# Delayed shift transposes, a reordered prologue, GpSimd for the second LayerNorm, and P.V over 512 queries in a causal attention and expert layer

### Which function is being tuned?

```python
mod = (silu(c) @ wmod).reshape(1, 6, 1, -1)
sa, ca, ga, sb, cb, gb = (mod[:, i] for i in range(6))
ga = (2 * (ga >= 0) - 1) * maximum(abs(ga), 0.25)          # gb alike
h = layernorm(x) * (1 + ca) + sa
q, k, v = to_heads(split(h @ W_qkv, 3))
attn = softmax(q @ k.T / sqrt(16) + alibi_bias + causal_mask)
x = x + ga * ((attn @ v) @ W_o)
h = layernorm(x) * (1 + cb) + sb
scores = softmax(h @ G)
w = scores kept for the top 2 of 8 experts, 0 for the others
gated = silu(h @ gate_w) * (h @ up_w)
out = sum_e w * (gated @ down_w) + sum_e w * ((h @ lora_A) @ lora_B)
x = x + gb * out
```

### What does the change do?

Six things change. P.V takes all columns of a chunk's block in one matmul (`MIX_PARTS = 1`) where it took them in two halves in successive slots. A turn's shift transpose is put two slots behind its last scan (`SHIFT_DELAY`). The prologue ends with tile 1's transposes: its Q and K products are interleaved with the scans of turn 0, its V products, the second pair of modulation columns and the gates move into slots beside the attention, tile 0's gathers come in three parts (pairs 0-1, 2-3, 4-7) instead of two, and ScalarE's queue issues some of the DMAs. The wait for the folded weights moves from the first exponential to the output of turn 4. Four matmuls on zeros run at the start. GpSimd applies the second LayerNorm, which VectorE did. Several buffers are laid over others, since the exponentials now start before the gates are done.

```diff
-LEAD = 8
+LEAD, LEAD_IN = 8, 4
-MIX_LAG = 3
+MIX_PARTS, MIX_LAG = 1, 3
+SHIFT_DELAY = 2
...
 def mix_blocks(t, j, half):
+    if MIX_PARTS == 1:
+        return [(kb, TOK * sub, col, w) for kb, sub, col, w in chunk_blocks(t, j)]
     cut = 2 * TOK if chunk_width(t, j) == TILE else TOK
...
-PROJECTION_AT, PROJECTION_STEP = {2: 4, 3: slots_before(8) + 2}, 2
+PROJECTION_AT, PROJECTION_STEP = {2: 8, 3: slots_before(8) + 2}, 2
+COLUMNS_AT = 1
+COLD = 4
+EARLY = 5
...
 def prologue():
-    steps = [("ln stats", 0, 0), ("rstd1", 0, 0), ("columns", 0, 0), ("ln apply", 0, 0)]
+    steps = [("ln stats", 0, 0), ("rstd1", 0, 0), ("ln apply", 0, 0), ("columns", 0, 0)]
     for c in range(CH):
         steps += [("tr", 0, c), ("modulate", 0, c)]
-    steps += [("ln stats", 1, 0), ("rstd1", 1, 0)]
-    for j in range(2 * CH):
+    for j in range(CH):
         steps += [("qk", 0, j), ("split", 0, j), ("store", 0, j)]
-    steps += [("gather q", 0, 0), ("gather k", 0, 0), ("gather q", 0, 1), ("gather k", 0, 1)]
-    for b in range(2):
-        steps += [("v", 0, b), ("v out", 0, b)]
-    steps += [("ln apply", 1, 0)]
+    steps += [("ln stats", 1, 0), ("rstd1", 1, 0), ("v", 0, 0), ("v out", 0, 0), ("gather q", 0, 0), ("gather k", 0, 0),
+              ("v", 0, 1), ("v out", 0, 1), ("gather q", 0, 1), ("gather k", 0, 1)]
+    for j in range(CH, 2 * CH):
+        steps += [("qk", 0, j), ("split", 0, j), ("store", 0, j)]
+    steps += [("ln apply", 1, 0), ("clear", 0, 0)]
     for c in range(CH):
         steps += [("tr", 1, c), ("modulate", 1, c)]
-    for j in range(2 * CH):
-        steps += [("qk", 1, j), ("split", 1, j), ("store", 1, j)]
-    for b in range(2):
-        steps += [("v", 1, b), ("v out", 1, b)]
-    steps += [("columns", 1, 0), ("gates", 0, 0)]
+    steps += [("gather q", 0, 2), ("gather k", 0, 2)]
     return steps
...
-                waiting.append(turn)
+                waiting.append([turn, SHIFT_DELAY if turn else 0])
...
-        if waiting:
-            turn = waiting.pop(0)
+        if waiting and waiting[0][1]:
+            waiting[0][1] -= 1
+        elif waiting:
+            turn = waiting.pop(0)[0]
             steps.append(("shift", turn, unit))
...
-    scan_up_to(scans_before(1))
+    for j in range(2 * CH):
+        scan_up_to(2 * j + 2)
+        steps += [("qk", 1, j), ("split", 1, j), ("store", 1, j)]
     shift_now()
-    steps += [("gather k", 1, 0), ("gather k", 1, 1)]
-    scan_up_to(scans_before(1) + LEAD)
+    steps += [("hop", 1, 0), ("rest", 0, 0)]
+    scan_up_to(scans_before(1) + LEAD_IN)
+    side[0] = [("v out", 1, 0), ("gather k", 1, 0), ("v", 1, 0)] + side.get(0, [])
+    side[1] = [("v out", 1, 1), ("gather k", 1, 1), ("v", 1, 1)] + side.get(1, [])
...
                 elif name == "rstd2":
                     ws = ws_of(n)
                     pool.wait_ge(x1_var, n + 1)
                     pool.tensor_tensor(ws.rstd, ws.ve, minus_half[:, 0:1], ALU.pow).then_inc(rstd2, 1)
+                    pool.wait_ge(rstd2, n + 1)
+                    pool.tensor_scalar(ws.yn, ws.xd, ws.mv[:, 0:1], ws.rstd,
+                                       ALU.subtract, ALU.mult).then_inc(n2, 1)
...
                     if chunk >= RING_CHUNKS:
-                        act.wait_ge(mixed, 2 * (chunk - RING_CHUNKS + 1))
-                    elif chunk == 0:
-                        act.wait_ge(gates_ready, 3)
-                        act.wait_ge(weights_ready, 1)
+                        act.wait_ge(mixed, MIX_PARTS * (chunk - RING_CHUNKS + 1))
...
                 elif name == "y out":
                     t, g = n // GROUPS, n % GROUPS
-                    act.wait_ge(mixed, 2 * chunks_before(n + 1))
+                    act.wait_ge(mixed, MIX_PARTS * chunks_before(n + 1))
+                    if n == GROUPS:
+                        act.wait_ge(weights_ready, 1)
...
-                elif name == "norm":
-                    ws = ws_of(n)
-                    dve.wait_ge(rstd2, n + 1)
-                    dve.tensor_scalar(ws.yn, ws.xd, ws.mv[:, 0:1], ws.rstd,
-                                      ALU.subtract, ALU.mult).then_inc(n2, 1)
...
+            pe.wait_ge(cold, 1)
+            for k in range(COLD):
+                pe.matmul(bank[:, 0, 0:384], stage[:, 0, 0, 0:128], stage[:, 0, 0, 128:512], start=True, stop=True)
             pe.wait_ge(consts, 16)
```

More of the change, by code:

```diff
@@ L38 @@
 ACC, MISC = 6, 7
+ORDER = (0, 1, 2, 3)
 RING = 16
@@ L76, in chunk_width, with tile_of @@
     return 2 * TOK if j == chunks_of(t) - 1 else TILE
+def tile_of(turn):
+    return ORDER[turn // GROUPS]
 def chunks_before(turn):
-    return sum(chunks_of(i // GROUPS) for i in range(turn))
+    return sum(chunks_of(tile_of(i)) for i in range(turn))
 def scans_of(turn):
-    t = turn // GROUPS
+    t = tile_of(turn)
     return [(pr, s, c) for pr in range(2) for s in range(SUBS) for c in range(t + 1)]
 def scans_before(turn):
-    return sum(2 * SUBS * (i // GROUPS + 1) for i in range(turn))
+    return sum(2 * SUBS * (tile_of(i) + 1) for i in range(turn))
 FFN_SLOTS = [("xd", 0), ("yq", 0), ("y", 1), ("yT", 2), ("yT out", 3), ("proj", 4), ("x1", 5), ("rstd2", 5),
-             ("norm", 6), ("hT", 7), ("hT out", 8), ("route", 9), ("route out", 10), ("gate", 10), ("route max", 11),
+             ("hT", 7), ("hT out", 8), ("route", 9), ("route out", 10), ("gate", 10), ("route max", 11),
              ("tanh", 11), ("gated", 11), ("route exp", 12), ("select", 13), ("weigh", 13), ("gT", 15),
@@ L98 @@
 FFN_LENGTH = 19
-ON_TENSOR = ("tr", "qk", "v", "yq", "yT", "proj", "hT", "route", "gate", "gT", "down")
+ON_TENSOR = ("columns", "gates", "tr", "qk", "v", "yq", "yT", "proj", "hT", "route", "gate", "gT", "down")
 FFN_PSUM = ("yq", "yT", "proj", "hT", "route", "gate", "gT", "down")
@@ L120, in beside @@
             by.setdefault(ffn_start(b) + k, []).append((name, b, 0))
+    by.setdefault(COLUMNS_AT, []).append(("columns", 1, 0))
+    by.setdefault(COLUMNS_AT + 2, []).append(("gates", 0, 0))
     for t in (2, 3):
@@ L167, in schedule @@
     for turn in range(TURNS):
-        for j in range(chunks_of(turn // GROUPS)):
-            for half in range(2):
+        for j in range(chunks_of(tile_of(turn))):
+            for half in range(MIX_PARTS):
                 mixes.setdefault(slots_before(turn) + 2 * j + MIX_LAG + half, []).append(("mix", turn, (j, half)))
@@ L230, in scan_goal @@
 def scan_goal(turn, x, slots, scan_up_to):
-    here = scans_before(turn + 1) + LEAD
+    here = scans_before(turn + 1) + (LEAD if turn else LEAD_IN)
     goal = scans_before(turn + 2) + LEAD if turn + 1 < TURNS else here
@@ L241, in shared_banks @@
 def shared_banks():
-    users = {4: ("qk", 1, 2), 5: ("qk", 1, 3), 7: ("columns", 1, 0)}
+    users = {4: ("qk", 0, 2), 5: ("qk", 0, 3), 7: ("v", 0, 1)}
     bank, before, k = {}, {}, 0
@@ L249, in shared_banks @@
             keys = [(name, a, 0)]
-        elif name in FFN_PSUM and n < TAIL or name in ("tr", "qk", "v") and n >= 2:
+        elif name in FFN_PSUM and n < TAIL or name in ("tr", "qk", "v") and n or (name, n) in (("columns", 1), ("gates", 0)):
             keys = [(name, n, a)]
@@ L332, in decoder_layer @@
         ring = probs[:, :, :].rearrange("p a b -> p (a b)")
-        wmod_sb = ring[:, 0:3072].rearrange("p (c e) -> p c e", c=CH)
-        silb = ring[:, 3072:3328].rearrange("p (c t) -> p c t", c=CH)
-        gates = ring[:, 3328:4352].rearrange("p (a e) -> p a e", a=2)
+        wmod0 = hT[:, 1, :, :]
+        wmod1 = vt[:, 8:16, :, :].rearrange("p a b c -> p (a b c)")[:, 0:4 * CH * DM].rearrange("p (c e) -> p c e", c=CH)
+        gates = yT_sb[:, 1, 0:2, :]
+        silb = yT_sb[:, 1, 2, 0:CH * TOK].rearrange("p (c t) -> p c t", c=CH)
         bank = ctx.enter_context(nc.psum_tensor("bank", [128, 8, 512], f32))
@@ L375, in decoder_layer @@
         c_in = sem("c_in")
+        cold = sem("cold")
         w_mod = [sem("w_mod0"), sem("w_mod1")]
@@ L380, in decoder_layer @@
         halves_in = sem("halves_in")
-        hop0 = sem("hop0")
-        hop1 = sem("hop1")
+        hop = [sem(f"hop{t}") for t in range(TILES)]
         made = sem("made")
@@ L395, in decoder_layer @@
         rstd1 = sem("rstd1")
+        ones_in = sem("ones_in")
         n1 = sem("n1")
@@ L404, in decoder_layer @@
         k_in = [[sem(f"k_in{t}{half}") for half in range(2)] for t in range(TILES)]
-        q0_in = [sem(f"q0_in{half}") for half in range(2)]
+        alibi_in = [sem(f"alibi_in{t}") for t in range(TILES)]
+        q0_in = [sem(f"q0_in{i}") for i in range(3)]
+        k0_in = [sem(f"k0_in{i}") for i in range(3)]
         q_in = [sem(f"q_in{g}") for g in range(GROUPS)]
@@ L447, in turn_end, with shift_rows_in, q_rows @@
         def turn_end(turn):
-            return UNIT[turn, chunks_of(turn // GROUPS) - 1, 1] + 2
+            return UNIT[turn, chunks_of(tile_of(turn)) - 1, 1] + 2
+        def shift_rows_in(queue, n):
+            pr = 2 * (n % GROUPS)
+            for par in range(2):
```

(133 more changed lines are left out.)

33 lines of the change are left out of this document (13 added, 20 removed).

### Where does the old version spend its time?

One profiled execution on the slowest core, in us unless ns is written; L12 is line 12 of the kernel. 1 busy time (PEld: TensorE's weight loads), 2 busy tenths in 40 slices (PEclk: granted clock), 3 DMA queues, 4 the chain that ended last, 5 costly groups with the idle time before them and its releaser, 6 DMA issues.

```text
span 682.4 us, 13585 instructions
## 1 busy us (share of the span) xinstructions
PE 596.0 (87%) x5416; PEld 288.9 (42%) x5416; DVE 445.2 (65%) x754; ACT 361.3 (53%) x754; POOL 34.6 (5%) x67
## 2 busy tenths in 40 slices
PE   3976588878998979889999999899899899899887
PEld 3553343434444435335434343343344444323364
DVE  3457356786776888675877789787797797201155
ACT  1100243345656555445766666567677676666732
POOL 1000200000000000000000000000000000000012
PEclk9985588998999998799999999999999999866999
DMA  6595712640110011026201010010000000000010
GB/s 192 196 216 202 184 28 98 135 82 10 27 37 23 2 34 34 10 94 119 58 3 42 2 42 2 2 41 1 18 2 1 18 2 1 15 3 1 1 39 32
DMA packets 22493, 34.96 MB, mean 51 GB/s; under 512 B 3568, under 2 KB 10608, under 8 KB 22352
## 3 DMA queue, kind: packets, MB, share of 16 engines
q1 hardware_dynamic: 22432, 34.10, 19.3%
HBM read 23.34 MB, written 11.80 MB: 51 GB/s over the span
## 4 chain that ended last, share of the span: by engine, by line
PE 58%; DVE 19%; ACT 6%; issue 3%; SPq 2%; DMA 2%; POOL 1%; ACTq 0%; DVEq 0%
PE bank L978 16%; PE bank L958 13%; DVE part_max L740 11%; PE bank L931 7%; ACT probs L626 4%; PE bank L1036 4%; PE bank L953 3%; PE bank L1054 3%; PE bank L888 2%; PE bank L1010 2%; PE bank L927 1%; PE bank L1026 1%; DMA qaug<-shift_rows 1%; DMA w_gu_sb<-w_gu 1%; PE bank L992 1%
## 5 line engine op out<-in xcount | busy, mean ns | idle before, releaser
L740 DVE TENSOR_REDUCE part_max<-bank 128x2 f32<-128x1024 f32 (+2 forms) x320 | 330.7, 1062 | 87.6 <-PE bank L931 83.8
L626 ACT ACTIVATE probs<-bank 128x512 f32<-128x512 f32 (+1 forms) x576 | 299.0, 572 | 163.7 <-PE bank L958 154.0
L978 PE MATMUL bank<-probs,vt 128*17 128x256 f32 (+1 forms) x2432 | 183.1, 380 | 2.3 <-ACT yT_sb L642 2.1
L958 PE MATMUL bank<-qaug,kaug 54*128 54x512 f32 (+3 forms) x640 | 152.7, 474 | 14.3 <-ACT probs L626 4.3
L931 PE MATMUL bank<-kaug,qaug 52*128 52x512 f32 (+3 forms) x640 | 134.9, 423 | 7.1 <-DVE part_max L740 6.3
L958 PEld LDWEIGHTS bank<-qaug,kaug 54*128 54x128 f32 x640 | 66.8, 195 | 87.3 <-ACT probs L626 35.8
L978 PEld LDWEIGHTS bank<-probs,vt 128*17 128x17 f32 x2432 | 42.9, 97 | 80.1 <-issue 57.9
L931 PEld LDWEIGHTS bank<-kaug,qaug 52*128 52x128 f32 x640 | 66.8, 200 | 15.8 <-DVE part_max L740 15.3
L953 PE MATMUL bank<-halves_sb 64*128 64x128 bf16 x512 | 38.6, 228 | 13.0 <-ACT probs L626 11.0
L927 PE MATMUL bank<-halves_sb 64*128 64x128 bf16 x512 | 41.3, 242 | 8.2 <-DVE part_max L740 7.8
L953 PEld LDWEIGHTS bank<-halves_sb 64*128 64x128 bf16 x512 | 16.6, 96 | 54.9 <-ACT probs L626 26.8
(11 more groups left out here) (117 smaller groups left out, 400.0 us busy)
## 6 DMA issues: line engine op xcount, KB each, us to landing
qk_parts<-stage SPq DMA_DIRECT2D x16, 512.0 KB, 2.8
kaug<-qk_parts SPq DMA_DIRECT2D x48, 128.0 KB
qaug<-qk_parts SPq DMA_DIRECT2D x72, 64.0 KB
xin<-x SPq DMA_DIRECT2D x4, 512.0 KB, 8.1
work_sb<-x SPq DMA_DIRECT2D x14, 128.0 KB, 2.2
out<-work_sb SPq DMA_DIRECT2D x14, 128.0 KB, 1.7
qaug<-qk_parts SPq DMA_DIRECT2D x12, 128.0 KB
probs<-wmod SPq DMA_DIRECT2D x1, 1024.0 KB, 7.7
```

The costliest lines, as they stand in the source:

```text
L626: act.activation(probs[:, at + par, 0:w], bank[:, BANK["scores", m + par, 0], 0:w], ACT.Exp, scale=SCALE).then_inc(exp_done, 1)
L740: dve.tensor_reduce(part_max[:, n % 2, :, SUBS * pr + s, c], bank[:, at:at + 2, 0:w], AX.X, ALU.max).then_inc(scan_max, 1)
L958: ins = pe.matmul(bank[:, BANK[name, m + par, 0], col:col + w], kaug[rows, 2 * g + pr, TOK * kb:TOK * (kb + 1)], qaug[rows, 2 * g + pr, TO ...
L978: ins = pe.matmul(bank[32 * hh:32 * hh + VC, ACC, query:query + w], vt[:, kb, GROUP * g + hh, :], probs[:, GROUP * (chunk % RING_CHUNKS) + ...
```

### How long did it take before?

| what | value |
|---|---|
| median of the timed runs | 682.43 us |
| the profiled execution's own time | 684.38 us |
| its span in the trace | 682.4 us |
| mean granted clock of TensorE, share of full | 0.935 |
| TensorE matmul busy | 596.0 us (87%) |
| VectorE busy | 445.2 us (65%) |
| ScalarE busy | 361.3 us (53%) |
| GpSimd busy | 34.6 us (5%) |
| P.V matmuls, L978 | 183.1 us, 2432 instructions |
| scores, L958, and scan products, L931 | 152.7 us and 134.9 us |

### What was expected?

TensorE was taken to set the pace from 120 to 600 us, and no engine before 90 us. From 682 us, minus 17 (P.V), 10 (shift transposes) and 18 (prologue), plus 1 (LayerNorm), gave 638 us, range 616 to 658 us.

### Faster or slower?

Run time went up by 4.0%.

The changed kernel takes 711.2 us, the median of 4 runs (708.88 to 715.22), where the kernel before takes 686.52 us beside it: 1.0402 times as long, 95% interval 1.0335 to 1.0468. It is slower, and 638 us were forecast. Times here are medians of all runs, while ratios and intervals are taken over the fast runs alone, so a ratio is not quite the quotient of the two times beside it. The profiled execution is the slowest of the four: 715.22 us, with a span of 713.4 us and a mean granted clock of 0.921. The traces of before and after are thus 31 us apart, where the medians are 25 us apart.

What follows compares the result with a forecast made beforehand.

Steps and rivals of the forecast that it cites:

- The P.V term: P.V in each of 144 chunks: one group of four heads fewer, 0.14 us each, counted as 17 us saved.
- the 0.14 us: In P.V: the fixed part of a 256-column group's 0.56 us at full clock; the other 0.42 us scales with columns.
- The shift transposes: TensorE waits 19.9 us in 12 places for VectorE's shift; two slots of other work cover most outside the prologue: 10 us saved.
- the way to lose: Strongest way to be not faster: delayed shift reaches SBUF late, 15 turns wait some 3.5 us each, 52 us, ending at 690 us.
- The prologue: Before the attention: first scores some 25 us earlier, about 7 us of TensorE work coming back later, so 18 us saved.
- The second LayerNorm: Moved to GpSimd, it takes work from VectorE, which isn't the limit; at the end it may add 1 us.

### Why was the prediction wrong?

**The main cause.** The scores of a chunk (four heads against one block of keys) take two slots of the program's order. All of a chunk's P.V in one slot, and none in the next, costs the 4%. Given to the old kernel alone, whole P.V made it 1.0414 times as long (715.03 beside 689.39 us); put back into halves in successive slots, the changed kernel took 682.7 us, 0.9961 of the one before (0.9869 to 1.0053); and with matmuls of 256 columns, but both halves in one slot, it took 712.22 us, 1.0333. So the place decides. The way it acts is TensorE's waits for the exponential to free one of three shared banks: 15.3 us before, 54.2 after, 59.3 with whole P.V alone, 10.6 with halves, 53.7 with both halves in one slot. In the changed kernel's trace a slot without P.V holds 0.73 us of TensorE's work and lasts 1.33 us, because the next scores wait 0.61 us for an exponential; the slot with P.V lasts 1.64 us, and ScalarE runs out of work at its end. Three banks don't carry ScalarE's surplus from one slot to the next. Two slots of the kernel before took 2.60 us, these two 2.97. More banks were not tried.

**The P.V term.** The prediction counted 0.14 us for each group of P.V saved, 17 us in all, on the ground that TensorE sets the pace from 120 to 600 us. P.V's busy time did fall, by 26.8 us (183.1 to 156.3). The step that failed is the one from busy time to time: the average (TensorE 91.59 of 100 us, ScalarE 63.14) hid that the halves were what kept TensorE occupied for as long as ScalarE needed. The saving lies in slots where TensorE sets the end, and more than that was lost in the slots where ScalarE does. A plain slot of the kernel before lasted 1.30 us, hardly less than the 1.33 us that the slot without P.V takes now, which suggests that a cheaper P.V had little to shorten there. 17 us less was forecast for this part, and alone it made the kernel 4.1% slower, some 28 us. Not all of that is waiting: the mean granted clock fell from 0.935 to 0.911 with it, and how the loss divides between the two was not tried.

**What the 0.14 us was.** It was read as a fixed cost of a group of matmuls. With both halves of a chunk behind each other in one slot P.V's busy time was 156.6 us with the old 2432 instructions, hardly more than with 1280 wide ones. So it is not a cost of the number or the width of the matmuls; it goes with breaking off P.V and going on with something else. Its size was about right: the sixteen in a row took 0.99 us up to the next matmul (536.85 to 537.84), two runs of eight 2 x 0.56 = 1.12 us.

**The shift transposes.** Putting them two slots later was to save 10 us of waiting for VectorE. The waits for the shift went from 19.9 to 1.4 us as said. But the rows arrive later too, and waits for their transfer rose from 1.4 to 20.7 us, 11.1 us of them at turn 4, the first of the second tile. The step that failed is to count the wait removed and not the transfer behind it. The timeline of the changed kernel:

```profile
131.16 5.61 SPq L543 DMA_DIRECT2D kaug<-qk_parts  x12
...
137.15 1.30 ACTq L473 DMA_DIRECT2D qaug<-shift_rows  x2
...
150.19 0.79 PE L993 MATMUL bank<-qaug,kaug 54*128 54x512 f32 x2 [11.11 <-DMA qaug<-shift_rows]
```

8 KB each, the rows are sent behind twelve transfers of 128 KB, at the last moment, and TensorE stands still until 150.19 us. With the transposes of turns 0 to 4 not delayed they went out at 130.05 us, ahead of the twelve, and the wait at turn 4 was gone, though the time of that kernel, 1.0317 of before, can't be told from the changed one's. The prediction named late rows as the way to lose, but as 3.5 us at each of 15 turns; they were late at three places, the prologue's end (6.7 us), turn 4 (11.1 us; turn 3, in which its rows are sent, has only six slots) and turn 8 (2.9 us).

That these rows are issued on ScalarE's queue and the large transfers on another (SyncE's) didn't spare them the wait. The Trainium skill says as much ("DMA: Bandwidth & Descriptors", Issuing engines are not separate DMA queues): transfers run on the same 16 engines whoever starts them. This trace agrees: the rows waited 11.1 us while the DMA engines, busy throughout, moved 125 to 133 GB/s.

**The prologue.** Moving work of the second tile out of it was to bring the first scores some 25 us earlier, 18 us net. Measured: the first exponential at 65.19 us, 11.0 us earlier than before (in the other kernels with this prologue between 59.8 and 66.6 us), and 11.3 us gained by the end of turn 2. The term was too large in part because a new wait stood in the way, again for shift rows:

```profile
59.18 0.40 PE L988 MATMUL bank<-halves_sb 64*128 64x128 bf16 x4 [6.65 <-DMA qaug<-shift_rows]
```

The rows were issued at 50.40 us, just before eight loads of tables, weights and input from 51.40 to 55.65 us; that these held them back is likely and wasn't tried. Then turn 3 took 34.3 us in place of 14.05 and gave back more than the gain. With halves in successive slots turn 2 ended at 119.80 us, 16 us earlier than before, and tile 0 still ended 2.8 us later. With the transposes of turns 0 to 4 not delayed turn 3 took 21.1 us, so some 13 of the 20 us lost there go with the delay: the 11.1 us wait and a spell at the half clock behind it. How much of the rest is the projection of tile 2, which the change put four slots later, was not tried.

**The second LayerNorm.** Moving it to GpSimd was to cost 1 us at the end, and the stretch behind the last turn grew from 31.15 to 34.90 us. With P.V back in halves it is 33.2 us, and in the old kernel with whole P.V alone 31.2 us, so the growth belongs to the rest of the change (33.2 to 35.0 us in all kernels that have it). About 2 us of it look to be the LayerNorm's, which was not tried alone: TensorE's waits for it in that stretch rose from 1.7 to 3.7 us. An operation on GpSimd takes 1228 ns, where VectorE took 407 ns (first before, then after):

```profile
L774 DVE TENSOR_SCALAR work_sb<-work_sb,mv,rstd 128x256 f32<-128x256 f32 x14 | 5.7, 407 | 0.9 <-POOL rstd L579 0.7
```

```profile
L602 POOL TENSOR_SCALAR work_sb<-work_sb,mv,rstd 128x256 f32<-128x256 f32 x14 | 17.2, 1228 | 1.5
```

The Trainium skill ("GPSIMD Engine Reference", Engine selection) calls GpSimd roughly line-rate for elementwise work with one input. This trace doesn't agree for an operation with two scalars per partition: it is three times as long, and the measurement decides.

**What stays open.** With ScalarE's exponentials cut to 128 columns of a bank from turn 4 on (the rest of the softmax left out) the kernel took 673.05 us with whole P.V and 662.62 us with P.V in halves in successive slots: the distance between the two shrank from 4.4% to 1.7% and didn't turn round. 22.0 us of waits for the exponential were still there with whole P.V; whether they are all of the rest wasn't tried. Why halves gained 20 us by this, when only 10.6 us of such waits had been seen with them, is open too.

### What carries over to other kernels?

Where engines hand over through few buffers, count the work of each engine slot by slot, not on average: a slot lasts as long as its slowest engine, and merging work from two slots into one makes both longer. Busy time that an engine spends while another empties its buffer is free, and taking it away gains nothing: here 26.8 us less of it went with 25 us more time. Before delaying a small transfer, look at what large ones will then stand ahead of it.

### What did the runs show of the hardware?

Matmuls of 256 columns in a row cost as much as half as many of 512: sixteen instructions took 1.06 us and eight took 1.05 us. A run of eight of 256 columns by itself took 0.63 us, so two of them 1.26 us; up to the matmul that follows it is 0.56 us for such a run, 0.99 us for the sixteen.

In the stall at turn 4 TensorE's granted clock fell to the lower level, 0.50 of 2.4 GHz, that is 1.2 GHz, and came back only after it had been at work again (windows of the changed kernel: length, busy us of TensorE, its weight loads, VectorE, ScalarE and GpSimd, then granted clock, DMA share and GB/s):

```profile
136.00:140.00 4.00, 2.35 (x32) 1.05 (x30) 2.29 (x2) 1.40 (x4) 0.00 (x0) 1.00 1.10 133
140.00:144.00 4.00, 0.00 (x0) 0.00 (x0) 0.07 (x1) 0.00 (x0) 0.00 (x0) 0.86 1.09 132
144.00:148.00 4.00, 0.00 (x0) 0.00 (x0) 0.00 (x0) 0.00 (x0) 0.00 (x0) 0.50 0.92 125
...
152.00:156.00 4.00, 4.00 (x10) 2.81 (x12) 1.01 (x2) 0.56 (x2) 0.00 (x0) 0.50 0.00 0
156.00:158.00 2.00, 1.96 (x20) 0.58 (x16) 1.23 (x1) 1.56 (x4) 0.00 (x0) 0.88 0.00 0
```

It stood idle from 139 us on, and from 152 to 156 us all of its 4.00 us of work ran at the lower level. So a wait of 11.1 us cost more than itself.
